# Second graph layer of a two-layer kernel: row bias from masked neighbour scores, and the larger of two exponentials in place of a leaky score

## The chip, the cores and the metric

One core of one Trainium2 chip. The time is the device time of one execution in microseconds (us); lower is better. Its engines: TensorE (PE; PEld is its weight load), VectorE (DVE), ScalarE (ACT), GpSimd (POOL), and SyncE (SP), which issues most DMAs.

## The reference, cut to what matters

`x` is 16 batches of 512 nodes with 256 features, `adj` a 512x512 graph that all batches share. Layer 0 is attention with 8 heads of 32, masked by `adj`, with residual and layer norm. Layer 1 is a graph attention layer of one head, `F1 = 128`, again with residual and norm. The change touches the scores of layer 1 alone:

```python
h = jnp.einsum('bnf,fo->bno', X, W)
att_self = jnp.einsum('bno,od->bnd', h, a[0])
att_neigh = jnp.einsum('bno,od->bnd', h, a[1])
e = att_self + jnp.swapaxes(att_neigh, 1, 2)
e = jax.nn.leaky_relu(e, ALPHA)                 # ALPHA = 0.2
e = e + NEG * (1.0 - adj)[None, :, :]           # NEG = -1e9
alpha = jax.nn.softmax(e, axis=-1)
out = jnp.einsum('bij,bjo->bio', alpha, h)
return jnp.concatenate([out, h], axis=-1)
```

## The kernel before

All engines run their own instruction stream; semaphores (`wait(engine, semaphore, count)`, `.then_inc`) order them. The work is a pipeline over batches. Iteration `b` holds the attention of batch `b` (the main batch), the projections of batch `b + 1` (`a` in the code) and layer 1 of batch `b - 1` (`c`); its last part, the second norm, falls into the iteration after. Iterations 0, 1, 15 and 16 are written out, 2 to 14 are a hardware loop. Iteration 0 has no layer 1 and iteration 16 nothing but layer 1, so that 15 iterations have both a main batch and a layer 1.

An iteration has 16 steps `u`, one for each head and half of the 512 query rows. In each step:

- PE (L551 to L561) transposes the normalized probabilities of step `u` into `pt_bank` (`probs_transposed`, L349: two groups of four, `s` = 0 and 1); in even steps it multiplies two heads' transposed probabilities with `v_heads` (`pv_pair`, L357); it forms the scores four steps ahead into `s_bank` (`scores`, L339), which waits for DVE's mask one step before those. Then comes what `beside` holds for this step.
- DVE (L894 to L908) masks the scores three steps ahead and takes their row minimum (`mask`, L727; two per step, the reciprocal of the row sum, L735, between them), then does what `beside` holds, then copies the second half of `pt_bank` to `pt` (`pt_second`, L739), and every fourth step the low part of the attention output (`ot_low`, L744).
- ACT (L691 to L702) copies the first half (`pt_first`, L590), every fourth step the high part (`ot_high`, L605), takes two exponentials two steps ahead (`exponential`, L584), then `beside`.
- POOL (L1035 to L1039) scales the probabilities one step ahead (`normalize`, L935), then `beside`.

PE's transposes of step `u` need both copies of step `u - 1`, since there is one `pt_bank` (L351). "pt(13)" below is a copy of step 13.

The order of all that stands in `beside` is set by a table of step numbers for each engine (`pe_step` L443, `act_step` L638, `dve_step` L843, `pool_step` L991). Within one step the order is that of the `if`s: on DVE and ACT layer 1's edge work comes ahead of the projections (`x`, `q`, `k`) and of the residual.

Layer 1's edges: PE forms `h` with four more columns, among them the self score times -ALPHA, the self score times 1 - ALPHA and minus the neighbour score (L835). In step 6 it spreads minus the neighbour score over all rows into the bank `m2` (L485). For each of the four row tiles ACT takes two parts of the leaky score from `m2` (`edge_parts`, L595), an affine one into `edge` and a Relu into `edge_relu`, which is `p1t` before its use; POOL subtracts them (`leaky`, L971); DVE adds the mask and takes the row minimum (`edge_mask`, L768); ACT takes the exponential with its row sum (L673). PE transposes the tile (`p1_transposed`, L391; step 12 tiles 0 and 1, step 14 tiles 2 and 3), ACT copies it to `p1t` (L689), and PE multiplies (`pv1`, L396).

Beside this in the middle of an iteration stand the projections of the next batch: PE's `q0` (step 7), `k0` (8), `q1` and `k1` (9) alternate between the banks `m0` and `m1`; the product in a bank waits until DVE has taken the low part of the one before (`qk_low`, L714), so `k1` waits for the `k_lo` of `k0`, in DVE's step 9 (L510 to L512).

## Time and profile before

| | |
|---|---|
| median of 3 runs | 1055.97 us (1055.89 to 1057.04) |
| the profiled execution: time, span | 1057.88 us, 1056.1 us |
| busy share of the span | PE 93%, DVE 74%, ACT 72%, POOL 65% |
| one batch in the timeline (from ACT's copy of `h` at 300.95 to the next at 362.82) | 61.87 us |

The span runs from the first to the last instruction of the profiled execution, the time also holds what lies around it. Busy shares are means over the whole; the profile's other views give, for a stretch, each engine's busy time, and in the timeline each instruction's start, its duration and, in brackets, the idle time ahead of it on its engine with the engine and tile that ended it. Times in the timeline are us from the start of the span.

### The profile page before, as it was taken

What the parts mean: (1) busy time and instruction counts of PE and PEld (TensorE: products, weight loads), DVE (VectorE), ACT (ScalarE), POOL (GpSimd) and SP (SyncE); (2) the same over time, 40 slices, a digit from 0 to 9 for tenths busy, and PEclk for the clock granted to TensorE, in tenths of its full rate; (3) what the DMA queues carried; (4) which work ended last, traced back from release to release, by engine and by line L of the source; (5) the groups of instructions that cost most, each with busy time, mean ns of one, the idle gap of its engine ahead of it and who ended that gap; (6) DMA issues with size and microseconds to landing.
All of it is one profiled execution on the core that took longest, in us unless ns stands there. A gap on an engine that the chain in (4) does not pass through costs nothing.

```text
span 1056.1 us, 25829 instructions
## 1 busy us (share of the span) xinstructions
PE 983.1 (93%) x7184; PEld 756.5 (72%) x7184; DVE 785.6 (74%) x2264; ACT 759.3 (72%) x1829; POOL 683.7 (65%) x1022
## 2 busy tenths in 40 slices
PE   5798999989999999999999999999999999999874
PEld 4576777767777777777777777787777768777563
DVE  5677786877878788787878878687887868778733
ACT  3566876858777686877868687786868768686833
POOL 1535657676676767667676766767676676767754
PEclk8799999999999999999999999999999999999986
DMA  7222051402315140231514124150411415031000
GB/s 190 69 55 67 22 120 42 115 8 72 85 40 119 40 97 23 69 90 40 119 34 96 29 63 96 40 119 23 101 35 56 103 40 119 20 98 42 21 21 20
DMA packets 50255, 70.14 MB, mean 66 GB/s; under 512 B 7344, under 2 KB 25392, under 8 KB 50224
## 3 DMA queue, kind: packets, MB, share of 16 engines
q1 hardware_dynamic: 49840, 68.71, 25.9%
q0 software_dynamic: 384, 1.05, 0.4%
q8 instruction: 15, 0.25, 0.1%
q14 instruction: 16, 0.13, 0.0%
HBM read 11.01 MB, written 8.39 MB: 18 GB/s over the span
## 4 chain that ended last, share of the span: by engine, by line
PE 71%; DVE 9%; issue 9%; SPq 4%; ACT 3%; DMA 2%; POOL 1%; DVEq 1%; ACTq 0%; POOLq 0%
PE o_bank L369 22%; PE pt_bank L353 15%; PE s_bank L346 10%; PE m L319 5%; PE m L321 4%; PE m L320 4%; SPq L249 4%; PE m L399 3%; PE m L482 3%; PE m L393 2%; DVE pt L742 2%; ACT probs L587 2%; DVE probs L731 2%; PE m L489 1%; DMA k_stack<-k_hi 1%
## 5 line engine op out<-in xcount | busy, mean ns | idle before, releaser
L939 POOL TENSOR_SCALAR probs<-probs,rden 128x512 f32<-128x512 f32 x512 | 374.9, 745 | 260.6 <-DVE rden L737 256.1
L731 DVE CUSTOM_DVE_ANT_0 probs<-s_bank,mask 128x512 f32<-128x512 f32 x512 | 349.0, 682 | 92.6 <-PE s_bank L346 80.0
L587 ACT ACTIVATE probs<-probs,row_min 128x512 f32<-128x512 f32 x512 | 367.9, 727 | 13.7 <-DVE row_min L731 13.7
L353 PE MATMUL pt_bank<-ident,probs 128*128 128x128 f32 x2048 | 275.1, 275 | 15.0 <-DVE pt L742 9.1
L353 PEld LDWEIGHTS pt_bank<-ident,probs 128*128 128x128 f32 x2048 | 233.1, 141 | 34.6 <-POOL probs L939 20.6
L369 PE MATMUL o_bank<-pt,v_heads 128*32 128x256 f32 x2048 | 246.7, 383 | 0.0
L593 ACT COPY pt<-pt_bank 128x512 f32<-128x512 f32 x256 | 151.6, 592 | 110.3 <-PE pt_bank L353 109.6
L346 PE MATMUL s_bank<-k_stack,q_stack 96*128 96x512 f32 x512 | 194.4, 454 | 28.7 <-DMA k_stack<-k_hi 15.1
L742 DVE COPY pt<-pt_bank 128x512 f32<-128x512 f32 x256 | 175.2, 684 | 11.2 <-PE pt_bank L353 10.7
L369 PEld LDWEIGHTS o_bank<-pt,v_heads 128*32 128x32 f32 x2048 | 108.3, 110 | 98.4 <-issue 22.0
L346 PEld LDWEIGHTS s_bank<-k_stack,q_stack 96*128 96x128 f32 x512 | 81.4, 191 | 93.4 <-issue 58.6
L973 POOL TENSOR_TENSOR edge<-edge,p1t 128x512 f32<-128x512 f32 x64 | 83.2, 1302 | 53.4 <-ACT p1t L602 53.4
L587 ACT ACTIVATION_READ_ACCUMULATOR probs<-probs,row_min 128x1 f32 x512 | 102.1, 199 | 0.0
L611 ACT CAST ot_hi<-o_bank 128x256 fp32r<-128x256 f32 x64 | 23.9, 373 | 88.0 <-PE o_bank L369 87.2
L737 DVE RECIPROCAL rden<-den 128x2 f32<-128x2 f32 x256 | 41.6, 163 | 52.3 <-ACT probs L587 50.3
L399 PEld LDWEIGHTS m<-h,p1t 128*128 128x128 f32 x512 | 63.5, 196 | 4.4 <-ACT p1t L689 2.0
L399 PE MATMUL m<-h,p1t 128*128 128x128 f32 x512 | 64.4, 280 | 1.4 <-ACT p1t L689 1.4
L771 DVE CUSTOM_DVE_ANT_0 edge<-edge,mask 128x512 f32<-128x512 f32 x64 | 53.7, 842 | 13.7 <-POOL edge L973 13.7
L748 DVE TENSOR_TENSOR ot_lo<-o_bank,ot_hi 128x256 fp32r<-128x256 f32 x64 | 27.0, 422 | 43.6 <-ACT ot_hi L611 43.6
L319 PE MATMUL m<-xt_hi,qkv_hi 128*128 128x512 f32 x128 | 52.2, 408 | 3.5 <-DVE xt_lo L711 3.5
L321 PE MATMUL m<-xt_hi,qkv_lo 128*128 128x512 f32 x128 | 50.5, 395 | 0.0
L320 PE MATMUL m<-xt_lo,qkv_hi 128*128 128x512 f32 x128 | 50.4, 393 | 0.0
(85 smaller groups left out, 1449.7 us busy)
## 6 DMA issues: line engine op xcount, KB each, us to landing
q_stack<-q_hi SPq DMA_DIRECT2D x128, 128.0 KB, 2.3
k_stack<-k_hi SPq DMA_DIRECT2D x124, 128.0 KB, 2.3
x_in<-in_x_dram SPq DMA_DIRECT2D x16, 512.0 KB, 3.4
q_stack<-q_lo SPq DMA_DIRECT2D x64, 128.0 KB, 2.3
out_dram<-z SPq DMA_DIRECT2D x16, 512.0 KB, 3.0
k_stack<-k_lo SPq DMA_DIRECT2D x60, 128.0 KB, 2.3
probs<-in_adj_dram SPq DMA_DIRECT2D x1, 1024.0 KB, 6.9
k_stack<-k_hi POOLq DMA_DIRECT2D x4, 128.0 KB, 4.9
```

The lines of the kernel that those rows point to most:

```text
L319: nc.tensor.matmul(dst, hi_w, hi_x, start=first, stop=False)
L320: nc.tensor.matmul(dst, hi_w, lo_x, start=False, stop=False)
L321: return nc.tensor.matmul(dst, lo_w, hi_x, start=False, stop=last)
L346: nc.tensor.matmul(s_bank[:, s, :], q_stack[:, head, q_tile], k_stack[:, head, :], start=True, stop=True).then_inc(scores_done, 1)
L353: mm = nc.tensor.transpose(pt_bank[:, s, kt, :], probs[:, u % RING, s, kt * P:(kt + 1) * P], ident[:, :])
L369: mm = nc.tensor.matmul(o_bank[row:row + DH, 0:HALF], v_heads[:, kt, (head + k) * DH:(head + k + 1) * DH], pt[:, (u + k) % RING, kt, :], s ...
L399: mm = nc.tensor.matmul(bank[:, i * P:(i + 1) * P], p1t[:, 2 * half + i, kt * P:(kt + 1) * P], h[:, kt, 0:O1], start=(kt == 0), stop=(kt = ...
L587: nc.scalar.activation(p, p, ACT.Exp, bias=row_min[:, u % RING, s:s + 1], scale=-1.0, accum_out=den[:, u % RING, s:s + 1]).then_inc(exp_do ...
L593: nc.scalar.copy(pt[:, u % RING, :, 0:P], pt_bank[:, 0, :, :]).then_inc(pt0_done, 1)
L731: nc.vector.tensor_tensor_reduce(probs[:, u % RING, s, :], s_bank[:, s, :], mask0[:, 2 * (u // H) + s, :], 1.0, TOP, ALU.add, ALU.min, row ...
L742: nc.vector.tensor_copy(pt[:, u % RING, :, P:2 * P], pt_bank[:, 1, :, :]).then_inc(pt1_done, 1)
L939: nc.gpsimd.tensor_scalar(p, p, rden[:, u % RING, s:s + 1], 1.0, ALU.mult, ALU.mult).then_inc(normed, 1)
```

## The change

The leaky score is never formed. Since the exponential rises and leaky relu is the larger of `e` and `ALPHA * e`, the exponential of the leaky score is the larger of two exponentials.

- DVE adds the mask to minus the neighbour score, straight from `m2`, with the row minimum (`edge_mask`); after the fourth tile it works out from the four minima the row maximum of the leaky score and the two biases, in four instructions on 128x4 elements (`edge_biases`). The columns of `h` now hold the self score and ALPHA times it.
- ACT takes two exponentials per tile, one with scale -1 into `edge`, one with scale -ALPHA into `edge_slow`, which is `p1t` (`edge_powers`). It reads `m2` no more.
- DVE takes the larger of the two, with the row sum (`edge_best`), in a scalar_tensor_tensor with an accumulated output.
- POOL's `leaky` is gone.
- PE waits, ahead of its first transpose of step 12, for `edges_masked` in place of `edges_done`, as the reader of `m2`.

The step tables move with it. Two semaphores go, two come (`edge_small`, `edges_raised`).

```diff
--- before
+++ after
@@ -113,6 +113,7 @@
         edge_min = sb("edge_min", [P, T])
+        edge_top = sb("edge_top", [P, 4, T])
         den1 = sb("den1", [P, T])
@@ -120,7 +121,7 @@
-        edge_relu = p1t
+        edge_slow = p1t
@@ -518,7 +519,7 @@
                         wait(pe, p1_done, 4 * c + 1)
-                        wait(pe, edges_done, 4 * c + 4)
+                        wait(pe, edges_masked, 4 * c + 4)
                         p1_transposed(0, m2)
@@ -592,15 +593,15 @@
-            def edge_parts(c, t):
-                wait(act, neigh_done, c + 1)
-                wait(act, h_copied, 2 * c + 2)
-                nc.scalar.activation(edge[:, t, :], m2[:, :], ACT.Identity, bias=h[:, t, O1:O1 + 1], scale=ALPHA)
+            def edge_powers(c, t):
+                wait(act, edge_small, 4 * c + 4)
                 wait(act, pv1_done, 2 * c)
-                nc.scalar.activation(edge_relu[:, t, :], m2[:, :], ACT.Relu, bias=h[:, t, O1 + 1:O1 + 2],
-                                     scale=ALPHA - 1.0).then_inc(edges_done, 1)
+                nc.scalar.activation(edge_slow[:, t, :], edge[:, t, :], ACT.Exp, bias=edge_top[:, 3, t:t + 1],
+                                     scale=-ALPHA)
+                nc.scalar.activation(edge[:, t, :], edge[:, t, :], ACT.Exp, bias=edge_top[:, 2, t:t + 1],
+                                     scale=-1.0).then_inc(edges_raised, 1)
@@ -637,10 +638,9 @@
                 "x1t0": 4, "x1t1": 4, "h": 5, "x0": 6, "x1": 6,
-                "edge0": 6, "edge1": 7, "edge2": 9, "edge3": 10,
+                "edge0": 10, "edge1": 11, "edge2": 12, "edge3": 13,
                 "q0": 7, "k0": 8, "q1": 9, "k1": 9,
-                "exp0": 11, "exp1": 11, "p1t0": 12, "p1t1": 12,
-                "exp2": 13, "exp3": 13, "p1t2": 14, "p1t3": 14,
+                "p1t0": 12, "p1t1": 12, "p1t2": 14, "p1t3": 14,
             }
@@ -667,11 +667,7 @@
                             if u == act_step[f"edge{t}"]:
-                                edge_parts(c, t)
-                            if u == act_step[f"exp{t}"]:
-                                wait(act, edges_masked, 4 * c + t + 1)
-                                nc.scalar.activation(edge[:, t, :], edge[:, t, :], ACT.Exp, bias=edge_min[:, t:t + 1],
-                                                     scale=-1.0, accum_out=den1[:, t:t + 1]).then_inc(p1_done, 1)
+                                edge_powers(c, t)
                     if has_next:
@@ -767,9 +763,27 @@
-                wait_apart(dve, dve_passed, leaky_done, 4 * c + t + 1)
-                nc.vector.tensor_tensor_reduce(edge[:, t, :], edge[:, t, :], mask1[:, t, :], 1.0, TOP,
+                wait_apart(dve, dve_passed, neigh_done, c + 1)
+                nc.vector.tensor_tensor_reduce(edge[:, t, :], m2[:, :], mask1[:, t, :], 1.0, TOP,
                                                ALU.add, ALU.min, edge_min[:, t:t + 1]).then_inc(edges_masked, 1)
+            def edge_biases(c):
+                wait(dve, edges_masked, 4 * c + 4)
+                wait(dve, h_copied, 2 * c + 2)
+                best, top, fast, slow = (edge_top[:, i, :] for i in range(4))
+                nc.vector.tensor_tensor(best, h[:, :, O1], edge_min[:, :], ALU.subtract).then_inc(edge_small, 1)
+                wait(dve, edge_small, 4 * c + 1)
+                nc.vector.scalar_tensor_tensor(top, best, ALPHA, best, ALU.mult, ALU.max).then_inc(edge_small, 1)
+                wait(dve, edge_small, 4 * c + 2)
+                nc.vector.tensor_tensor(fast, h[:, :, O1], top, ALU.subtract).then_inc(edge_small, 1)
+                nc.vector.tensor_tensor(slow, h[:, :, O1 + 1], top, ALU.subtract).then_inc(edge_small, 1)
+            def edge_best(c, t):
+                wait_apart(dve, dve_passed, edges_raised, 4 * c + t + 1)
+                nc.vector.scalar_tensor_tensor(edge[:, t, :], edge[:, t, :], 1.0, edge_slow[:, t, :], ALU.mult, ALU.max,
+                                               accum_out=den1[:, t:t + 1]).then_inc(p1_done, 1)
@@ -831,7 +845,7 @@
             for k in range(C):
-                for col, (part, factor) in enumerate(((0, -ALPHA), (0, 1 - ALPHA), (1, -1.0), (1, 0.0))):
+                for col, (part, factor) in enumerate(((0, 1.0), (0, ALPHA), (1, -1.0), (1, 0.0))):
                     nc.vector.tensor_scalar(w1[:, k, O1 + col:O1 + col + 1], w1_a[:, part, k:k + 1], factor, None, ALU.mult)
@@ -842,7 +856,7 @@
                 "left0": 0, "left1": 1, "residual1": 3, "moments1": 3,
-                "edge0": 9, "edge1": 11, "edge2": 12, "edge3": 13, "rden0": 14, "rden1": 15,
+                "edge0": 7, "edge1": 8, "edge2": 9, "edge3": 9, "best0": 11, "best1": 12, "best2": 13, "best3": 14, "rden0": 14, "rden1": 15,
                 "x0": 7, "x1": 7, "q0": 8, "k0": 9, "q1": 10, "k1": 10, "v0": 11, "v1": 12,
@@ -863,6 +877,10 @@
                                 edge_mask(c, t)
+                                if t == T - 1:
+                                    edge_biases(c)
+                            if u == dve_step[f"best{t}"]:
+                                edge_best(c, t)
                         for half in range(2):
@@ -968,11 +986,6 @@
-            def leaky(c, t):
-                wait(pool, edges_done, 4 * c + t + 1)
-                nc.gpsimd.tensor_tensor(edge[:, t, :], edge[:, t, :], edge_relu[:, t, :], ALU.subtract
-                                        ).then_inc(leaky_done, 1)
             def add_bo(b, half):
@@ -990,7 +1003,7 @@
                 "x_bo0": 0, "v2": 0, "norm0": 1, "late_norm0": 2, "norm1": 3, "x_bo1": 4,
-                "v3": 5, "late_norm1": 6, "leaky0": 7, "leaky1": 8, "leaky2": 9, "leaky3": 11,
+                "v3": 5, "late_norm1": 6, 
                 "z_right": 12, "v0": 13, "v1": 14,
@@ -1008,9 +1021,6 @@
                             first_norm(c, 1)
-                        for t in range(T):
-                            if u == pool_step[f"leaky{t}"]:
-                                leaky(c, t)
                         if u == pool_step["z_right"]:
```

The hunk of the semaphores' names is left out.

VectorE, step 9, before, from the second mask's pair of rows on (`ISA` is the masked score with its minimum, the row under it reads the minimum out):

```order
L731 ISA probs,row_min<-s_bank,mask 128x512
L731 ISA row_min 128x1
L771 ISA edge,edge_min<-edge,mask 128x512
L771 ISA edge_min 128x1
L716 SCALAR_TENSOR_TENSOR k_lo<-m,bias_k,k_hi 128x512
L742 COPY pt<-pt_bank 128x4x128
```

And in the changed kernel:

```order
L727 ISA probs,row_min<-s_bank,mask 128x512
L727 ISA row_min 128x1
L767 ISA edge,edge_min<-m,mask 128x512
L767 ISA edge_min 128x1
L767 ISA edge,edge_min<-m,mask 128x512
L767 ISA edge_min 128x1
L775 TENSOR_TENSOR edge_top<-h,edge_min 128x4
L777 SCALAR_TENSOR_TENSOR edge_top<-edge_top 128x4
L779 TENSOR_TENSOR edge_top<-h,edge_top 128x4
L780 TENSOR_TENSOR edge_top<-h,edge_top 128x4
```

Ahead of `k_lo` there are now two neighbour scores and the four small bias instructions, where one masked score stood.

VectorE, step 14, before, from the second mask on:

```order
L731 ISA probs,row_min<-s_bank,mask 128x512
L731 ISA row_min 128x1
L777 RECIPROCAL rden<-den 128x2
L757 TENSOR_TENSOR y<-m,x_bo 128x512
L763 BN_STATS stats<-y 128x6 x2
L766 BN_AGGR moments<-stats 128x2 x2
L742 COPY pt<-pt_bank 128x4x128
```

And in the changed kernel, where `edge,den<-edge,p1t` is `edge_best` of tile 3:

```order
L727 ISA probs,row_min<-s_bank,mask 128x512
L727 ISA row_min 128x1
L785 SCALAR_TENSOR_TENSOR edge,den<-edge,p1t 128x512
L791 RECIPROCAL rden<-den 128x2
L753 TENSOR_TENSOR y<-m,x_bo 128x512
L759 BN_STATS stats<-y 128x6 x2
L762 BN_AGGR moments<-stats 128x2 x2
L738 COPY pt<-pt_bank 128x4x128
```

The last of the four stands ahead of the residual `y`; before, step 14 had none.

ScalarE, from the softmax exponentials of step 12 on, before (`L689` copies the first two transposed tiles, `L673` are the edge exponentials of tiles 2 and 3):

```order
L587 ACTIVATE probs,den<-probs,row_min 128x512 x2
L689 COPY p1t<-m 128x512 x2
L593 COPY pt<-pt_bank 128x4x128
L587 ACTIVATE probs,den<-probs,row_min 128x512 x2
L673 ACTIVATE edge,den<-edge,edge_min 128x512 x2
L593 COPY pt<-pt_bank 128x4x128
```

And in the changed kernel, where `p1t<-edge,edge_top` and `edge<-edge,edge_top` are the two exponentials of a tile:

```order
L588 ACTIVATE probs,den<-probs,row_min 128x512 x2
L601 ACTIVATE p1t<-edge,edge_top 128x512
L603 ACTIVATE edge<-edge,edge_top 128x512
L685 COPY p1t<-m 128x512 x2
L594 COPY pt<-pt_bank 128x4x128
L588 ACTIVATE probs,den<-probs,row_min 128x512 x2
L601 ACTIVATE p1t<-edge,edge_top 128x512
L603 ACTIVATE edge<-edge,edge_top 128x512
```

Tile 2's pair is now ahead of the copies and of the `pt` copy of step 13, and tile 3's is where the two exponentials of tiles 2 and 3 were.

## Rows read from the trace of the kernel before

Step 9 begins on DVE at 313.16, step 12 on ACT at 326.79.

**Rows 1.** The page's first lines: span, engine, busy time, share.

```profile
span 1056.1 us, 25829 instructions
...
PE 983.1 (93%) x7184; PEld 756.5 (72%) x7184; DVE 785.6 (74%) x2264; ACT 759.3 (72%) x1829; POOL 683.7 (65%) x1022
```

**Rows 2.** Busy us (instructions) of PE, PEld, DVE, ACT, POOL by stretch.

```profile
315.00:319.00 4.00, 4.00 (x23) 3.21 (x22) 3.58 (x10) 4.00 (x10) 2.13 (x2) 1.00 0.00 0
...
sum 64.00, PE 62.21 PEld 48.70 DVE 49.75 ACT 48.74 POOL 43.45; mean PE 3.89 PEld 3.04 DVE 3.11 ACT 3.05 POOL 2.72
```

**Rows 3.** Groups of instructions: GpSimd's leaky subtraction.

```profile
L973 POOL TENSOR_TENSOR edge<-edge,p1t 128x512 f32<-128x512 f32 x64 | 83.2, 1302 | 53.4 <-ACT p1t L602 53.4
```

**Rows 4.** DVE timeline, steps 7 and 8 (start, us, what, [idle]).

```profile
306.28 1.29 DVE L711 TENSOR_TENSOR xt_lo<-m,xt_hi 128x512 fp32r<-128x512 f32 x2 [0.66 <-ACT xt_hi L574]
...
311.57 0.75 DVE L716 SCALAR_TENSOR_TENSOR q_lo<-m,bias_q,q_hi 128x512 fp32r<-128x512 f32 x1 [0.78 <-ACT q_hi L581]
```

**Rows 5.** DVE timeline, step 9.

```profile
314.13 0.69 DVE L731 CUSTOM_DVE_ANT_0 probs<-s_bank,mask 128x512 f32<-128x512 f32 x1
...
314.75 0.74 DVE L771 CUSTOM_DVE_ANT_0 edge<-edge,mask 128x512 f32<-128x512 f32 x1
...
315.42 0.74 DVE L716 SCALAR_TENSOR_TENSOR k_lo<-m,bias_k,k_hi 128x512 fp32r<-128x512 f32 x1
```

**Rows 6.** DVE timelines, small dependent instructions: prologue, and in the loop.

```profile
19.42 0.29 DVE L830 CUSTOM_DVE_ANT_0 x1t<-w,x1t 128x128 f32<-128x128 f32 x1
...
19.75 0.29 DVE L830 CUSTOM_DVE_ANT_0 x1t<-w,x1t 128x128 f32<-128x128 f32 x1
...
300.46 0.17 DVE L737 RECIPROCAL rden<-den 128x2 f32<-128x2 f32 x1 [0.70 <-ACT probs L587]
300.71 0.69 DVE L731 CUSTOM_DVE_ANT_0 probs<-s_bank,mask 128x512 f32<-128x512 f32 x1
```

**Rows 7.** PE timeline, step 9: first product of k1.

```profile
316.64 0.40 PE L319 MATMUL m<-xt_hi,qkv_hi 128*128 128x512 f32 x1
```

**Rows 8.** ACT timeline, steps 12 and 13.

```profile
328.53 0.37 ACT L611 CAST ot_hi<-o_bank 128x256 fp32r<-128x256 f32 x1 [1.17 <-PE o_bank L369]
...
330.22 1.13 ACT L689 COPY p1t<-m 128x512 f32<-128x512 f32 x2
331.25 0.59 ACT L593 COPY pt<-pt_bank 128x512 f32<-128x512 f32 x1
...
333.15 0.71 ACT L673 ACTIVATE edge<-edge,edge_min 128x512 f32<-128x512 f32 x1
333.76 0.20 ACT L673 ACTIVATION_READ_ACCUMULATOR edge<-edge,edge_min 128x1 f32 x1
```

**Rows 9.** DVE timeline, steps 14 and 15.

```profile
333.29 0.17 DVE L737 RECIPROCAL rden<-den 128x2 f32<-128x2 f32 x1
333.54 0.69 DVE L731 CUSTOM_DVE_ANT_0 probs<-s_bank,mask 128x512 f32<-128x512 f32 x1
...
334.24 0.67 DVE L757 TENSOR_TENSOR y<-m,x_bo 128x512 f32<-128x512 f32 x1
...
335.96 0.69 DVE L742 COPY pt<-pt_bank 128x512 f32<-128x512 f32 x1
...
337.26 0.67 DVE L731 CUSTOM_DVE_ANT_0 probs<-s_bank,mask 128x512 f32<-128x512 f32 x1
```

**Rows 10.** PE timeline, steps 14 and 15.

```profile
332.61 1.04 PE L353 MATMUL pt_bank<-ident,probs 128*128 128x128 f32 x8
...
336.87 1.04 PE L353 MATMUL pt_bank<-ident,probs 128*128 128x128 f32 x8
337.66 0.82 PE L346 MATMUL s_bank<-k_stack,q_stack 96*128 96x512 f32 x2
```

**Rows 11.** PE timeline of the tail: first layer-2 transposes.

```profile
1037.24 1.11 PE L393 MATMUL m<-ident,edge 128*128 128x128 f32 x4 [5.53 <-ACT edge L673]
```

**Rows 12.** DVE timeline of the tail: the slowest masked score.

```profile
1036.06 1.74 DVE L771 CUSTOM_DVE_ANT_0 edge<-edge,mask 128x512 f32<-128x512 f32 x1
```

More of the change, by code:

```diff
@@ L192, in gat_kernel @@
         neigh_done = sem("neigh_done")
-        edges_done = sem("edges_done")
-        leaky_done = sem("leaky_done")
         edges_masked = sem("edges_masked")
+        edge_small = sem("edge_small")
+        edges_raised = sem("edges_raised")
         p1_done = sem("p1_done")
```

## The prediction

> **What bounds the kernel.** First the page's busy shares: TensorE is busy for 93% of the 1056.1 us span, VectorE for 74%, ScalarE for 72%, GpSimd for 65% [rows 1]. TensorE is the bound, and its own work is not touched. Then busy time by stretch over one batch (its period is 61.87 us): sixteen stretches of 4 us hold 62.21 us of PE in 64, so that only 1.8 us per batch is idle, and in the middle of the batch, where the changed work lies, a stretch has 4.00 of 4 us of PE, while DVE has 3.58 and ACT 4.00 [rows 2]. So work taken off ACT or GpSimd there buys nothing by itself. What can move the time is a product that TensorE waits for and now gets later. The rest was read in the timelines of DVE, ACT and PE of that batch, step by step. All times below are of that batch. A slot is the distance between two starts on an engine.
>
> **What goes away.** GpSimd loses four subtractions of 1302 ns each per batch, 5.2 us [rows 3]. It is not the bound, and they go from steps 7 to 11, where the stretch shown has no idle time of PE: worth nothing. ACT loses per batch eight reads of the matmul bank and four exponentials with sums, and gets eight exponentials without sums. The old exponential's accumulator read starts 0.61 us after it, and the exponential itself lasts 0.71 [rows 8]; without a read I take a slot of 0.61, bounds 0.59 (the duration of a copy) and 0.71. Twelve passes become eight, so ACT gains some 2.5 us per batch: off steps 6, 7 and 9, where nothing waits for ACT that is not waiting for TensorE anyway. But its edge work now stands in steps 10 to 13, and this is not free.
>
> **VectorE, steps 7 and 8.** A masked neighbour score enters ahead of xt_lo and one ahead of q_lo. DVE waits there for ACT, 0.66 and 0.78 us [rows 4], and a mask slot is 0.62 [rows 5], so both go into the gaps: nothing. Without that cover q0 and q_lo would come 0.6 us later each; q0 starts right behind xt_lo, so that is 0.6 us per batch at PE if ACT's part came early.
>
> **VectorE, step 9: a new wait.** Before, one masked edge score (slot 0.67) stood between the step's second mask, 314.13, and k_lo, 315.42 [rows 5]. Now two neighbour scores and the four small bias instructions stand there. The scores: 314.75 + 0.62 + 0.69 puts the end of the second at 316.06. A small instruction that waits on one ahead: from reciprocal to mask the loop's slot is 0.25; bounds 0.17, its own duration, and 0.33, the spacing of dependent instructions in the prologue [rows 6]. I take 0.25, being the same loop with its register waits. 0.1 to start, three times 0.25 and 0.1 for the fourth, which waits for nothing, give k_lo at about 316.85 instead of 315.42, done 0.74 later at 317.6. TensorE's k1 product reuses the bank m1 that k_lo reads and starts now at 316.64 [rows 7]. So PE waits **0.95 us** (bounds 0.6 and 1.25). Behind k1 stand v0 and all attention steps, so it is lost; 15 batches less the last, which has no k1 but waits in the same step for the masks and the copy of pt behind the same instructions.
>
> **ScalarE and VectorE, steps 12 to 15: a second new wait.** In step 12 ACT runs in time with TensorE: ot_hi started at 328.53 after a wait of 1.17 us for the o_bank product [rows 8]. Its exponentials end at 330.22. Before, the two copies to p1t came next, and pt(13) at 331.25. Now edge2, two exponentials, stands ahead of the copies: all behind it comes 1.22 later, pt(13) at 332.47, done 0.59 later at 333.05. TensorE's transposes of step 14 started at 332.61 [rows 10] and need that copy: 0.45 us late. After pt(13) come the softmax exponentials of step 13, and behind them edge3. Before, from pt(13) to the first edge exponential was 1.90 us [rows 8]; now 332.47 + 1.90 = 334.37, and edge3's two end 0.61 + 0.71 later at 335.7.
>
> On DVE two things follow. The reciprocal of step 14, at 333.29 before [rows 9], needs those later exponentials and comes about 1.2 later at 334.5; the mask after it at 334.75 (the same 0.25 behind it as in [rows 9]). Then best3, in this order ahead of the residual and of pt(14), waits for edge3 until 335.75. Its cost is not in the trace: an fp32 two-tensor pass between SBUF tiles had a slot of 0.67 [rows 5]; below it lies the score mask's 0.62 [rows 5], above it the slowest of that kind, 1.74 beside GpSimd [rows 12]. I take 0.67, the same shape with nothing new on GpSimd beside it. The residual then starts at about 336.45 instead of 334.24 and pt(14) at 338.2 instead of 335.96, **2.2 us** later [rows 9]. TensorE's step 15 begins by nature at 336.87 [rows 10], plus 0.45; its second transposes need pt(14), done 0.69 later at 338.9, and its second score product needs the mask after pt(14), which before ended at 337.93 (337.26 + 0.67) [rows 9] and held it already (it closes the pair of 0.82 that begins at 337.66 [rows 10]). That mask is 2.2 later, so PE leaves step 15 2.2 us late. The 0.45 us is inside this.
>
> best0 to best2 take the places of the old edge masks at the same slot, and cost nothing while DVE has gaps behind them; their cover is DVE's wait for ot_hi in step 12.
>
> **The sum.** Per batch 0.95 + 2.2 = 3.15 us at TensorE. Steps 0 to 5, which hold most of PE's 1.8 us of idle time, are chained to TensorE's own products and move with it: no recovery. Fifteen iterations have both a main batch and a previous one: 47 us. Less 1 us for the last, whose step 13 has no more masks. In the tail, TensorE waits 5.53 us for the first exponential, until 1037.24 [rows 11]. There GpSimd's 1.3 us and the contended masks go, and from the start of that wait at 1031.7 four masks, the biases, two exponentials and best0 stand in a row: 2.5 + 0.9 + 1.2 + 0.75 = 5.35, thus 1037.1: even. The profiled span of 1056.1 becomes 1102. The run that was profiled took 1057.88, which is 1.8 more than its span; the median of the runs is 1055.97, and with 46 us on top the forecast is **1102 us**. With the small instructions, the exponentials and best at the low ends a batch loses about 2.5 us (1093), at the high ends some 3.9 (1114).
>
> **Rivals.** *A. best takes twice its slot, 0.67 us more.* It reads two fp32 tiles from SBUF and keeps a sum beside; if the engine needs a second pass for that, the slot doubles. Against it: the old masked edge score also reads two such tiles and keeps a minimum, in 0.67 [rows 5]; for it: that is another instruction. Only best3 lies on the path, best0 to best2 have gaps: 15 times 0.67 = 10 us more, 1112 us. The Trainium skill, "Vector Engine (DVE) Microarchitecture Reference", section 7, says that the scalar-tensor-tensor form with two SBUF sources that are not bf16 runs at half throughput, both read ports being taken; by that rule it is this rival, and no row shows that form here.
>
> *B. Only the wait of step 9 is real.* If pt(13) is not needed at 332.6, or ACT catches up (it has 2.5 us less to do), the chain through edge3 stays hidden: 15 times 0.95, 1070 us. Against it: ACT's start in step 12 is set by TensorE, so no lead carries over.
>
> *C. Faster.* The place is step 9 and step 14, and the point at which it decides is whether k_lo is done by 316.64 and best3's input by 334.2. If the small instructions issue back to back, and ScalarE enters step 12 a microsecond early, no new wait arises; TensorE's idle 1.8 us per batch, part of it behind DVE and GpSimd, could then shrink by half with ACT 2.5 us and GpSimd 5.2 us lighter: 15 times 0.9, 1042 us. For it speak the shares, DVE at 74% having room on average; against it the timelines, where DVE and ACT have no room in these very steps.
>
> *D. No change*, all new work hidden and no wait shortened: 1056.
>
> **Chances.** Forecast 0.61, A 0.13, B 0.12, C 0.10, D 0.04. About 0.2% (2 us) is what a measurement of this kernel can tell from nothing. Faster only in C: 0.10; same in D: 0.04; slower in the forecast, A and B: 0.86. The range takes in the bounds of the costs, A, and the upper part of what lies between B and the forecast (one wait whole, the other half): 1076 to 1118.
>
> **What would show it.** In the changed profile: a new wait of PE in the q/k products for DVE's k_lo, about 0.9 us, 14 times; a wait of PE's transposes for ACT's pt copy, about 0.4 us, and for DVE's pt copy, about 1 us; a wait of DVE's best3 for ACT of about 0.9 us; a period of 65.0 us. PE's share falls to about 89%. best at a mean of 0.7 to 0.75 us says the forecast, at 1.3 says A. PE's middle steps without idle time, or a period under 62 us, would make it wrong.

## The result, and the profile after

The changed kernel takes 1119.7 us (median of 4 runs, 1118.33 to 1120.56) against 1056.51 us for the one before (4 runs, 1055.89 to 1057.38): a ratio of 1.060, with a 95% interval of 1.058 to 1.062. It is slower, 63 us by the medians. The forecast had been 46 us more, with a range up to 1118. The profiled execution took 1119.72 us with a span of 1117.9 us, 61.8 more than the span of before; the accounts below are made against this span.

The page's first lines and its row of the instruction queue, which answer to [rows 1]:

```profile
span 1117.9 us, 25879 instructions
...
PE 1006.3 (90%) x7184; PEld 763.1 (68%) x7184; DVE 834.9 (75%) x2456; ACT 720.0 (64%) x1701; POOL 598.4 (54%) x958
...
q14 instruction: 77, 0.63, 0.2%
```

ScalarE is 39 us lighter and GpSimd 85 us, and the kernel is slower all the same: TensorE fell from 93% to 90% of a longer span. Its own busy time grew too, by 23 us, with the same number of instructions; some 8.5 us of this are stretches of lower clock, a part that the prediction does not have and that is taken up below. The last row is another: the queue that brings in instruction code moved 77 packets and 0.63 MB, where the same row of the page of before says 16 and 0.13 MB.

**Step 9.** DVE's timeline at the end of the step (start, us, instruction, idle time ahead of it), which answers to [rows 5]:

```profile
323.79 0.69 DVE L767 CUSTOM_DVE_ANT_0 edge<-m,mask 128x512 f32<-128x512 f32 x1
...
324.40 0.69 DVE L767 CUSTOM_DVE_ANT_0 edge<-m,mask 128x512 f32<-128x512 f32 x1
...
325.13 0.16 DVE L775 TENSOR_TENSOR edge_top<-h,edge_min 128x4 f32<-128x4 f32 x1
325.32 0.16 DVE L777 SCALAR_TENSOR_TENSOR edge_top<-edge_top 128x4 f32<-128x4 f32 x1
325.52 0.16 DVE L779 TENSOR_TENSOR edge_top<-h,edge_top 128x4 f32<-128x4 f32 x1
325.60 0.15 DVE L780 TENSOR_TENSOR edge_top<-h,edge_top 128x4 f32<-128x4 f32 x1
325.68 0.74 DVE L712 SCALAR_TENSOR_TENSOR k_lo<-m,bias_k,k_hi 128x512 fp32r<-128x512 f32 x1
```

The dependent small instructions start 0.19 and 0.20 us apart, not 0.25. **Steps 14 and 15** on the same engine, which answer to [rows 9]:

```profile
344.38 0.17 DVE L733 RECIPROCAL rden<-den 128x2 f32<-128x2 f32 x1 [0.59 <-ACT probs L588]
...
345.71 0.92 DVE L785 SCALAR_TENSOR_TENSOR edge<-edge,p1t 128x512 f32<-128x512 f32 x1 [0.38 <-ACT edge L603]
346.57 0.08 DVE L785 DVE_READ_ACCUMULATOR edge<-edge,p1t 128x1 f32 x1
346.57 0.15 DVE L791 RECIPROCAL rden<-den 128x2 f32<-128x2 f32 x1
346.65 0.67 DVE L753 TENSOR_TENSOR y<-m,x_bo 128x512 f32<-128x512 f32 x1
...
348.37 0.69 DVE L738 COPY pt<-pt_bank 128x512 f32<-128x512 f32 x1
...
353.39 0.69 DVE L727 CUSTOM_DVE_ANT_0 probs<-s_bank,mask 128x512 f32<-128x512 f32 x1 [2.39 <-PE pt_bank L354]
```

DVE waits for the softmax exponentials, then for the edge exponential, and best3 costs 0.86 us until the next work starts (0.92, less the overlap) where 0.67 had been taken. The last row is the top of DVE's hardware loop; more on it below. ScalarE's rows behind this, which answer to [rows 8]:

```profile
340.17 0.71 ACT L601 ACTIVATE p1t<-edge,edge_top 128x512 f32<-128x512 f32 x1
340.78 0.71 ACT L603 ACTIVATE edge<-edge,edge_top 128x512 f32<-128x512 f32 x1
341.40 1.05 ACT L685 COPY p1t<-m 128x512 f32<-128x512 f32 x2
342.34 0.59 ACT L594 COPY pt<-pt_bank 128x512 f32<-128x512 f32 x1
```

An exponential without a sum takes a slot of 0.61, as taken, and the copy of pt(13) stands behind two of them. What TensorE makes of it, from its timeline, answering to [rows 7, 10]:

```profile
326.48 0.50 PE L320 MATMUL m<-xt_hi,qkv_hi 128*128 128x512 f32 x1 [0.63 <-DVE k_lo L712]
...
343.07 1.06 PE L354 MATMUL pt_bank<-ident,probs 128*128 128x128 f32 x8 [0.36 <-ACT pt L594]
...
347.36 0.60 PE L354 MATMUL pt_bank<-ident,probs 128*128 128x128 f32 x4
349.21 0.63 PE L354 MATMUL pt_bank<-ident,probs 128*128 128x128 f32 x4 [1.25 <-DVE pt L738]
349.72 0.50 PE L347 MATMUL s_bank<-k_stack,q_stack 96*128 96x512 f32 x1
350.40 0.50 PE L347 MATMUL s_bank<-k_stack,q_stack 96*128 96x512 f32 x1 [0.17 <-DVE row_min L727]
...
361.26 0.63 PE L354 MATMUL pt_bank<-ident,probs 128*128 128x128 f32 x4 [0.57 <-DVE pt L738]
```

The waits that the prediction named are there: for k_lo, for ACT's copy of pt(13), for DVE's copy of pt(14). The sure measure of what they cost is how far the same instruction lies behind its place of before, since earlier losses move everything in a batch alike:

| instruction of the batch | before | after | difference | grown by |
|---|---|---|---|---|
| DVE, xt_lo of step 7 | 306.28 [rows 4] | 315.32 | 9.04 | |
| PE, k1's first product, step 9 | 316.64 [rows 7] | 326.48 | 9.84 | 0.80 |
| PE, transposes of step 14 | 332.61 [rows 10] | 343.07 | 10.46 | 0.62 |
| PE, transposes of step 15 | 336.87 [rows 10] | 347.36 | 10.49 | 0.03 |
| DVE, pt(14) | 335.96 [rows 9] | 348.37 | 12.41 | 1.92 |

The two waits cost 0.80 + 0.62 + 0.03 + 1.92 = 3.37 us per batch, against 3.15 forecast. But the period, from ACT's copy of h to the next, is about 66.0 us in most batches (65.92 to 66.26) where it was 61.88, and 66.9 in four. So 4.12 less 3.37, 0.75 us, is lost in each pass of the loop on something else, and 0.9 more in those four batches. The last batch with a k1 agrees: the same waits lie in it and no top of the loop, and it lost 3.38.

**The 0.75 us: instruction code for DVE's loop.** Of the waits grouped by engine and releaser, two rows of DVE end at the first mask of the loop body:

```profile
DVE probs L727 <- PE pt_bank L354: 19.5, 8, 2.6
...
DVE probs L727 <- issue: 9.7, 4, 2.6
```

Eight times and four, 12 idle stretches of 2.4 us on average, one for each of 12 passes of the loop. The releaser named is no cause: PE had finished that product long before, and in four of the stretches the profile names none. TensorE feels only 0.75 us of each, most of it at the wait of 361.26 above; the rest falls beside work that it has at hand. With 61 more packets and 0.50 MB on the instruction queue than before, it is 5 packets and 42 KB per pass. Experiments 1, 6, 7, 9 and 10 test this. The Trainium skill, "Runtime: NRT & Kernel Launch", section "Instruction fetch mechanics", says that most engines hold two blocks of 256 instructions, fetched ahead in sequence, and that a taken branch to code outside them stops the engine until it is fetched. The trace agrees in the stop, 2.3 to 2.6 us per pass; no run here shows the size of the blocks.

**The 0.9 us in four batches: TensorE's clock.** Busy time by stretch around the wait of step 15 in one of them (busy us and instructions of PE, PEld, DVE, ACT and POOL, then the granted clock, the DMA share and GB/s):

```profile
414.00:416.00 2.00, 0.79 (x5) 0.61 (x5) 1.93 (x8) 2.00 (x5) 0.05 (x1) 1.00 0.00 0
416.00:418.00 2.00, 1.83 (x11) 1.55 (x11) 1.01 (x4) 0.31 (x2) 1.31 (x2) 0.83 0.02 8
418.00:420.00 2.00, 2.00 (x11) 2.00 (x11) 0.58 (x1) 0.00 (x0) 0.00 (x0) 0.50 0.02 4
420.00:422.00 2.00, 2.00 (x16) 1.46 (x16) 2.00 (x10) 0.59 (x1) 1.61 (x3) 0.82 0.00 0
422.00:424.00 2.00, 2.00 (x16) 1.27 (x13) 1.42 (x5) 0.89 (x3) 1.36 (x2) 1.00 0.02 4
```

PE stood still for 1.25 us up to 415.21 and for 0.17 more before 416.40. Then the granted clock fell from 1.00 to 0.50, which is the level of 1.2 GHz, and was back at 422. Summed over the stretches, 2 x (0.17 + 0.50 + 0.18) = 1.7 us of TensorE's work are lost; the period shows 0.9 of it, the rest lies over the wait that DVE's late loop causes: in experiment 1, where that wait is gone, such a batch has 66.9 us against 65.24, the whole 1.7. The trace of before has no such fall in a batch. Five such falls, these four and one in the last iteration, make 8.5 of the 23 us by which TensorE's busy time grew. The rest of that growth they do not explain: experiment 3, in which no batch has a fall, still shows 996.1 us, 13 more than before.

**The last iteration**, 52.67 us against 47.43, lost 5.24. TensorE waits there for pt behind the two neighbour scores and the biases, then for ScalarE's pt behind the edge exponentials and the copies, then for DVE's pt behind best3:

```profile
1052.16 1.07 PE L354 MATMUL pt_bank<-ident,probs 128*128 128x128 f32 x4 [1.64 <-DVE pt L738]
...
1067.00 1.07 PE L354 MATMUL pt_bank<-ident,probs 128*128 128x128 f32 x8 [1.33 <-ACT pt L594]
...
1073.12 0.63 PE L354 MATMUL pt_bank<-ident,probs 128*128 128x128 f32 x4 [1.40 <-DVE pt L738]
```

At the first place before had 0.47 us, at the others nothing, and it had a wait of 0.58 us earlier in the iteration that is gone: 1.17 + 1.33 + 1.40 - 0.58 = 3.3 us. Behind the 1.64 us the granted clock was 0.55 and 0.60 for two stretches of 2 us, which is 1.7 more.

**The account.** The first two batches +2.1 and +2.5; 11 regular ones 11 x 3.37 = 37.1; the loop's code 11 x 0.75 = 8.3; the clock 4 x 0.9 = 3.6; the last batch with a k1, +3.4; the last iteration +5.2; the start -0.6. Together 61.6 of the 61.8 us. The tail is even, 27.0 us after the last copy of h against 27.2.

### The profile page after: what moved, and what is told of

It is laid out like the page before. It is cut to its first block, busy times and chain, and to the rows that moved or that the text cites. A ratio compares the mean times of both kernels' runs of the same rounds, so it can differ in the third digit from the quotient of the medians.

```text
span 1117.9 us, 25879 instructions
## 1 busy us (share of the span) xinstructions
PE 1006.3 (90%) x7184; PEld 763.1 (68%) x7184; DVE 834.9 (75%) x2456; ACT 720.0 (64%) x1701; POOL 598.4 (54%) x958
## 3 DMA queue, kind: packets, MB, share of 16 engines
q0 software_dynamic: 384, 1.05, 0.4%
## 4 chain that ended last, share of the span: by engine, by line
PE 49%; DVE 18%; issue 16%; ACT 11%; SPq 2%; DVEq 1%; DMA 1%; POOL 1%; ACTq 1%; POOLq 0%
PE o_bank L370 17%; PE pt_bank L354 10%; PE s_bank L347 5%; ACT probs L588 5%; PE m L320 3%; PE m L400 3%; DVE probs L727 3%; PE m L483 3%; PE m L321 3%; PE m L322 3%; DVE pt L738 2%; SPq L250 2%; DVE edge L767 2%; DVE y L753 2%; ACT edge L603 2%
## 5 line engine op out<-in xcount | busy, mean ns | idle before, releaser
L957 POOL TENSOR_SCALAR probs<-probs,rden 128x512 f32<-128x512 f32 x512 | 354.6, 705 | 444.8 <-DVE rden L733 440.1
L354 PE MATMUL pt_bank<-ident,probs 128*128 128x128 f32 x2048 | 279.4, 276 | 43.9 <-DVE pt L738 32.2
L594 ACT COPY pt<-pt_bank 128x512 f32<-128x512 f32 x256 | 150.1, 586 | 150.6 <-PE pt_bank L354 150.2
L347 PE MATMUL s_bank<-k_stack,q_stack 96*128 96x512 f32 x512 | 199.4, 457 | 29.4 <-DVE row_min L727 16.9
L738 DVE COPY pt<-pt_bank 128x512 f32<-128x512 f32 x256 | 175.1, 684 | 14.7 <-PE pt_bank L354 9.5
L785 DVE SCALAR_TENSOR_TENSOR edge<-edge,p1t 128x512 f32<-128x512 f32 x64 | 58.1, 908 | 23.4 <-ACT edge L603 23.4
L400 PEld LDWEIGHTS m<-h,p1t 128*128 128x128 f32 x512 | 68.0, 208 | 4.3 <-ACT p1t L685 2.0
L400 PE MATMUL m<-h,p1t 128*128 128x128 f32 x512 | 69.3, 294 | 1.4 <-ACT p1t L685 1.4
L767 DVE CUSTOM_DVE_ANT_0 edge<-m,mask 128x512 f32<-128x512 f32 x64 | 42.6, 686 | 11.1 <-PE m L490 11.1
```

The lines of the kernel that those rows point to most:

```text
L347: nc.tensor.matmul(s_bank[:, s, :], q_stack[:, head, q_tile], k_stack[:, head, :], start=True, stop=True).then_inc(scores_done, 1)
L354: mm = nc.tensor.transpose(pt_bank[:, s, kt, :], probs[:, u % RING, s, kt * P:(kt + 1) * P], ident[:, :])
L400: mm = nc.tensor.matmul(bank[:, i * P:(i + 1) * P], p1t[:, 2 * half + i, kt * P:(kt + 1) * P], h[:, kt, 0:O1], start=(kt == 0), stop=(kt = ...
L594: nc.scalar.copy(pt[:, u % RING, :, 0:P], pt_bank[:, 0, :, :]).then_inc(pt0_done, 1)
L738: nc.vector.tensor_copy(pt[:, u % RING, :, P:2 * P], pt_bank[:, 1, :, :]).then_inc(pt1_done, 1)
L957: nc.gpsimd.tensor_scalar(p, p, rden[:, u % RING, s:s + 1], 1.0, ALU.mult, ALU.mult).then_inc(normed, 1)
```

## The experiments

The theory after the result had four parts, each in time that TensorE waits: the step 9 biases, ScalarE's order in steps 12 and 13, best3 in step 14, and the loop's code. The rivals were that one of them stands for all (remove it and all is well), that best is slow in itself, or that what one gives back the next takes. Times are medians; each ratio is to the kernel before in the same set, with its 95% interval; the period is that of the regular batches.

**1. The loop moved, the work unchanged.** 40 memsets of one element each, into a tile of their own, ahead of all of DVE's work:

```diff
+        pad = sb("pad", [P, 40])
...
+            for i in range(40):
+                nc.vector.memset(pad[:, i:i + 1], 0.0)
```

> The changed kernel with 40 more DVE instructions (a one-element memset each, into a tile of its own) at the very start of DVE's stream, where DVE is idle for 5.4 us anyway. Theory F (code loading): at the top of the hardware loop DVE has 12 times an idle stretch of 2.3 to 2.6 us ahead of its first mask, and the instruction queue moved 77 packets where it moved 16 before; the loop's instructions no longer lie within what the engine holds, because they are 13 more and begin 13 later. Moved on by 40, they lie well again: the 12 stretches go, the instruction queue comes back to about 20 packets, and the time falls by 12 to 14 us, to about 1106 us. The Trainium skill, Runtime: NRT & Kernel Launch, section Instruction fetch mechanics, says that an engine holds two blocks of 256 instructions and that a taken branch to a target outside them waits for a fetch. Rival G: the stretch is a true wait, for TensorE's transposes as the timeline names it, or comes with the loop body being longer wherever it lies: then nothing changes, 1120 us.

1110.65 us, ratio 1.051 (1.047 to 1.054), period 65.24. The page's row of the instruction queue:

```profile
q14 instruction: 17, 0.14, 0.0%
```

The idle stretches at the loop's top are gone, and 40 more instructions make the kernel 9 us faster. The mechanism is confirmed and its size was over-estimated: of each 2.4 us TensorE feels 0.76. Three batches still have 66.9 us, with the clock at 0.5.

**2. The biases behind k_lo.** The same four instructions, called after step 9's k_lo:

```diff
-                                if t == T - 1:
-                                    edge_biases(c)
...
+                    if has_prev and u == dve_step["edge3"]:
+                        edge_biases(c)
```

> The changed kernel with the four small bias instructions behind k_lo in DVE's step 9 in place of ahead of it. Theory W1: TensorE's k1 waits because k_lo stands behind them and a second neighbour score; without the four (0.67 us from the first to k_lo with the wait ahead) the wait of 0.6 to 0.9 us per batch shrinks to 0.1 to 0.2, 14 batches: 1119.7 - 9 = about 1110 us. Rival: what is taken from k_lo is given back at once by the copy of pt and the next masks, which stand behind the biases all the same: 1118 to 1120.

1107.95 us, 1.049 (1.045 to 1.052), period 65.25. TensorE's timeline lists no wait for k_lo any more; k1's first product starts 15.83 us behind ACT's copy of h, where it was 16.49 in the changed kernel and 15.70 before. That is 0.75 us of the period from the move of 0.55 us of DVE work. What was lost in step 9 was lost for good, and comes back when the wait goes.

**3. ScalarE's exponentials earlier.** Only the steps of edge1 to edge3 are changed:

```diff
-                "edge0": 10, "edge1": 11, "edge2": 12, "edge3": 13,
+                "edge0": 10, "edge1": 10, "edge2": 11, "edge3": 11,
```

> The changed kernel with ACT's edge pairs in steps 10, 10, 11, 11 in place of 10, 11, 12, 13, where ACT's timeline has idle time of 1.45 us ahead of pt(11) and 1.35 us ahead of ot_hi. Theory W2a: the wait of steps 14 and 15 is mostly ACT's order: pt(13) and the exponentials behind edge2, edge3 behind those, best3 waiting for edge3. Then TensorE's 0.5 us wait for pt(13) and DVE's waits for edge3 and for the exponentials of step 13 go, and what is left is best3's own slot of 0.85 us: 1.4 us less per batch, 15 batches, about 1098 us. Rival W2b: it is DVE's sheer work in steps 11 to 14 (best at 0.85 us beside the rest), and ACT only follows: less than 5 us gained, 1115 or more.

1087.77 us, 1.031 (1.027 to 1.035), period 64.1: 32 us less, the largest part by far and more than expected. In TensorE's timeline the same places as in the rows 347.36 to 350.40 above (one batch later) now read:

```profile
404.27 1.21 PE L354 MATMUL pt_bank<-ident,probs 128*128 128x128 f32 x8
405.36 0.49 PE L347 MATMUL s_bank<-k_stack,q_stack 96*128 96x512 f32 x1
406.04 0.50 PE L347 MATMUL s_bank<-k_stack,q_stack 96*128 96x512 f32 x1 [0.18 <-DVE row_min L727]
```

The wait for pt(14) is gone though best3 still stands ahead of it, and with it the falls of the clock in the batches. So the second wait was mainly that of ScalarE's order, which held back DVE's reciprocal and best3 at once. The last iteration keeps a wait as long as the changed kernel's 1.64 us, and here no fall of the clock follows it (1.00 in every stretch of 2 us up to 1050):

```profile
1022.39 0.63 PE L354 MATMUL pt_bank<-ident,probs 128*128 128x128 f32 x4 [1.63 <-DVE pt L738]
```

**4. best earlier too.** On top of experiment 3:

```diff
-                "edge0": 7, "edge1": 8, "edge2": 9, "edge3": 9, "best0": 11, "best1": 12, "best2": 13, "best3": 14, "rden0": 14, "rden1": 15,
+                "edge0": 7, "edge1": 8, "edge2": 9, "edge3": 9, "best0": 11, "best1": 11, "best2": 12, "best3": 13, "rden0": 14, "rden1": 15,
```

> As the one before, and DVE's four larger-of-two passes in steps 11, 11, 12, 13 in place of 11, 12, 13, 14, so that step 14 has the load of the kernel before. Theory W2a: the last 0.85 to 1 us per batch of the second wait goes too: 13 to 15 us below the run with ACT alone, about 1085 us. Rival W2b: steps 11 and 12 are now overfull on DVE and hold up the copies of pt: no better than with ACT alone, about 1098.

1082.2 us, 1.026 (1.022 to 1.030), period 63.8. Only 5.6 us less, where 13 to 15 had been expected. The expectation counted best3's whole slot as lost in step 14; once ScalarE was early, TensorE waited only 0.18 us there, so there was no more to give back than that and its like.

**5. All of it together.** Experiments 1, 2 and 4 in one kernel.

> The three edits and the 40 added DVE instructions together: ACT's pairs in steps 10, 10, 11, 11, DVE's larger-of-two passes in 11, 11, 12, 13, the small bias instructions behind k_lo. With ACT and DVE moved the run was at 1082.2, period 63.8 us against 61.9 before. Taking k_lo ahead of the biases took 0.7 us off the period, the 40 instructions 0.8: if the three causes are apart, the period is 62.3 and the time about 1061. If they cover one another (a batch that is no longer held up in step 9 is held up later), it stays above 1068.

1064.58 us, 1.008 (1.005 to 1.010), period 62.32. The parts add up: 63.8, less 0.75 of experiment 2, less 0.76 of experiment 1, gives 62.29.

**6 and 7. The loop of the kernel before, moved.** 14 and 28 memsets at the same place in the kernel before, whose loop body is shorter.

> The kernel before with 14 more one-element memsets at the start of DVE's stream; nothing else. Theory F (where the loop's instructions lie): its loop is 13 instructions shorter than the changed one's, so that only a narrow range of starts makes it lie badly; by the counts of the built programs 14 or 28 falls into it if the changed kernel at 0 does and at 40 does not. If it does: 12 idle stretches of over 2 us at the top of DVE's loop, about 77 packets in the instruction queue, and about 10 us more, 1066. If not: 16 or 17 packets and 1056. Rival (the length of the body alone): 16 packets and 1056 with 14 and with 28.

> As the one before, with 28 more instructions in place of 14. Theory F: one of the two, or neither if the narrow range lies between, shows the stretches and about 77 packets and 1066; the rival says 1056 for both.

1054.51 and 1056.06 us (one run each), 16 instruction packets in both, no idle stretches. If there is a place where the shorter body is hit, these two do not stand on it. That one of the two would be hit, as experiment 6 expected, did not come true. They say nothing for the code theory and nothing against it, and led to experiments 9 and 10, where the body is made as long as the changed kernel's.

**8. The neighbour scores spread out.** On top of experiment 5, edge2's mask from step 9 to step 8:

```diff
-                "edge0": 7, "edge1": 8, "edge2": 9, "edge3": 9, "best0": 11, "best1": 11, "best2": 12, "best3": 13, "rden0": 14, "rden1": 15,
+                "edge0": 7, "edge1": 8, "edge2": 8, "edge3": 9, "best0": 11, "best1": 11, "best2": 12, "best3": 13, "rden0": 14, "rden1": 15,
```

> As the first of this call, and the third masked neighbour score moved from DVE's step 9 to step 8, where DVE has 0.84 us of idle time ahead of ot_lo: k_lo then has one score ahead of it, as in the kernel before. TensorE's wait for k_lo goes wholly: 0.1 to 0.4 us per batch less than the first, 1056 to 1059. Were ACT and GpSimd, now lighter by 2.5 and 5.2 us per batch, worth anything to TensorE, it would fall below 1054; I expect not.

1059.66 us (12 runs), 1.0029 (1.0014 to 1.0044), period 61.88: that of the kernel before to a hundredth. All the added work is now hidden, and the work taken from ScalarE and GpSimd still buys nothing: TensorE's waits in a batch are the ones of before, in place and size, but for one of 0.15 us (0.22, 0.26, 0.41 and 0.75 us against 0.23, 0.26, 0.41 and 0.74). What is left over is in the last iteration, 50.12 us against 47.43, with waits for DVE's copies of pt of 1.05 and 1.20 us where before had 0.47 and 0.58:

```profile
994.26 1.09 PE L355 MATMUL pt_bank<-ident,probs 128*128 128x128 f32 x4 [1.05 <-DVE pt L741]
```

Around it the granted clock was 0.95, 0.50 and 0.69 in three stretches of 2 us, from 992 to 998. So 2 x (0.05 + 0.50 + 0.31) = 1.7 of these 2.7 us are the clock again, and not the waits themselves.

**9 and 10. The kernel before with a loop as long as the changed one's, at two places.** Waits that are already satisfied lengthen the body in step 10 by 17 instructions; memsets ahead place it. Experiment 9 has 17 of these (421 instructions ahead of the loop and 287 in it, by the counts of the program; the changed kernel has 417 and 283, and four more in the body that the trace shows as accumulator reads), experiment 10 has 57:

```diff
+        pad = sb("pad", [P, 17])
...
+            for i in range(17):
+                nc.vector.memset(pad[:, i:i + 1], 0.0)
...
+                        if has_late and u == 10:
+                            for _ in range(34):
+                                dve.wait_ge(consts_done, 2)
```

> The kernel before with 17 satisfied waits more in DVE's loop body (step 10) and 17 memsets at the start of its stream, so that its loop begins and ends at the same place as the changed kernel's, without any of the change's work. Theory F (the loop's place and length together): 12 idle stretches of over 2 us at the top of DVE's loop, about 77 packets in the instruction queue, and 8 to 12 us more than before, about 1067. Rival: the stretch belongs to the change's own waits: 16 packets, 1057 to 1058.

> The same lengthened loop of the kernel before, begun 40 instructions later (57 memsets ahead). Theory F: no stretches, 17 packets, 1057 to 1058, that is 8 to 12 us below the one before. If only the length counts: as the one before, about 1067.

Experiment 9 took 1067.65, 1068.88 and 1070.35 us, ratio 1.011 (1.007 to 1.016), period 62.88; a fourth execution of it took 2272 us, which nothing here explains, and is left out. DVE's timeline at the top of the loop, and the instruction queue:

```profile
337.19 0.69 DVE L745 COPY pt<-pt_bank 128x512 f32<-128x512 f32 x1
340.45 0.69 DVE L734 CUSTOM_DVE_ANT_0 probs<-s_bank,mask 128x512 f32<-128x512 f32 x1 [2.57 <-PE pt_bank L354]
```

```profile
q14 instruction: 77, 0.63, 0.2%
```

Experiment 10, with 40 instructions more and the same body, took 1057.92 us (10 runs), 1.0007 (0.9987 to 1.0026), period 61.9. The same place of its timeline, and its queue:

```profile
337.03 0.69 DVE L745 COPY pt<-pt_bank 128x512 f32<-128x512 f32 x1
337.79 0.69 DVE L734 CUSTOM_DVE_ANT_0 probs<-s_bank,mask 128x512 f32<-128x512 f32 x1
```

```profile
q14 instruction: 17, 0.14, 0.0%
```

So the stretch needs nothing of the change's arithmetic. It comes with the length and the place of the loop's body in DVE's instructions, 12 times a run at 2.55 to 2.84 us, and in the kernel before it costs some 12 us, about 1 us per pass.

**11 and 12. Spending GpSimd's free time.** With GpSimd lighter, its late normalisation could move out of TensorE's way, on top of experiment 8 (11) and, as the control, in the kernel before (12):

```diff
-                "x_bo0": 0, "v2": 0, "norm0": 1, "late_norm0": 2, "norm1": 3, "x_bo1": 4,
-                "v3": 5, "late_norm1": 6, 
+                "x_bo0": 0, "v2": 0, "norm0": 1, "late_norm0": 7, "norm1": 3, "x_bo1": 4,
+                "v3": 5, "late_norm1": 9, 
```

> The kernel with everything spread (1059.7, period 61.9 as before), and on GpSimd the second norm in steps 7 and 9 in place of 2 and 6, into the idle time that the subtractions left. In steps 2 to 5 TensorE still waits for probs from GpSimd (0.26 us) and for DVE (0.42 and 0.75 us) per batch. If GpSimd's load there sets them, the first goes and part of the others: 4 to 10 us less, 1050 to 1056. If DVE and ACT set them, it stays at 1059.

> The same move of the second norm in the kernel before, where GpSimd's steps 7 to 9 still hold the subtractions: if the room that these leave is what makes the move possible, this gains less than in the other or loses; if the room was there anyway, it gains the same, 4 to 10 us.

Experiment 11 took 1059.59 us (12 runs), 1.0024 (1.0007 to 1.0041), no different from experiment 8. The wait for GpSimd's scaled tile went, and the wait for DVE's pt grew from 0.42 to 0.90 us: one took the other's place. Experiment 12 took 1093.55 us, 1.035 (1.032 to 1.038). TensorE's waits, by releaser (us in total, times, longest), and those of SP's DMA queue:

```profile
PE s_bank L346 <- DMA k_stack<-k_hi: 39.6, 45, 5.6
```

```profile
SPq L297 <- POOL z L968: 390.7, 15, 44.6
```

Before, the first was 15.1 us in 7 waits and the second 150.6 us. The later normalisation holds up the store that waits for it, and the loads of the k stack stand behind that store in SP's queue. In experiment 11 the same move costs nothing. There the store waits longer as well (328.5 us against 152.9 in experiment 8), but the loads still come in time: TensorE's wait for the k stack stays at 14.7 us. That GpSimd's free steps 7 to 11 make this difference is argued, not tested. That is the one thing that GpSimd's relief allowed, and it did not turn into time. None of the twelve is measurably faster than the kernel before.

## Why the prediction was right and wrong

**Right: direction, both places and what they are made of.** Step 9 cost 0.80 us per batch, forecast 0.95. The small instructions start 0.19 and 0.20 apart instead of 0.25, which accounts for most of the 0.15; experiment 2 removed the wait and got 0.75 back. The forecast's own sum has a slip here: 0.1, three times 0.25 and 0.1 behind 316.06 give 317.01 for k_lo and a wait of 1.1 us, not 316.85 and 0.95. The four small instructions took 0.55 us from the first to k_lo. Steps 12 to 15 cost 2.57 us, forecast 2.2. The transposes of step 14 came 0.62 late, of which 0.36 is the wait on ACT (forecast 0.45). Of the 0.37 us by which the whole is larger, 0.19 is best3, 0.86 us a slot where 0.67 had been chosen between 0.62 and 1.74. By experiments 3 and 4, ScalarE's order carries most of it (1.9 us of the period) and best3's place 0.36. The last 0.44 us, which experiment 8 won back, comes from the two neighbour scores that stand together in step 9, and about half of it still lies there: k1's second product stands 16.16 us behind ACT's copy of h in experiment 5 and 15.91 in experiment 8, and only from step 14 on is the difference 0.40. The prediction had priced these two at TensorE's k1 alone; that they cost something in step 14 too was not in its chain.

**Right: what was costed at nothing.** The scores of steps 7 and 8 fit DVE's gaps, and the tail is even. The relief of ScalarE and GpSimd is worth nothing: experiment 8 has the period of before with both of them lighter. That also answers rival C, whose point was that a lighter engine shortens TensorE's idle time. C's 1042 us and D's 1056, with all new work hidden, were both refuted by the time itself; what D describes is nearly reached in experiment 8, by another order.

**The step that failed is "The sum".** It multiplied the waits between engines by 15 and took everything else as unchanged. Two things were not unchanged. DVE's loop body grew from 270 to 283 instructions and began 13 later, and fetching its code now stops DVE in each pass: 8.3 us of the total, over 9 by experiment 1. The new wait of 1.25 us on TensorE was followed in 4 batches, and its like in the last iteration, by a stretch of the granted clock at or near 0.5: 3.6 + 1.7 us. The page of before could have shown neither, but its row of the instruction queue, 16 packets for a kernel with loops, could have raised the question of what a longer body does to it. The term for the last iteration was mis-sized as well: 3.15 less 1 had been taken and 5.24 measured, since three waits of 1.3 to 1.6 us stand there, two of them where TensorE had not waited at all, and the clock fell too. The first two batches together gave 1.7 us less than twice 3.15. Of the 15.8 us between the forecast's 46 and the measured 61.8, code is 8.3, the clock outside the last iteration 3.6, the last iteration 3.1, the larger per-batch waits 12 x 0.22 = 2.6; the first two batches, the start and rounding take back 1.8.

**Rival A**, best at twice its slot, was refuted by the rows. In DVE's timeline of the tail:

```profile
1099.80 0.69 DVE L785 SCALAR_TENSOR_TENSOR edge<-edge,p1t 128x512 f32<-128x512 f32 x1 [0.52 <-ACT edge L603]
```

This is the same instruction on the same shape, with GpSimd idle beside it: 0.69 us, a slot of 0.61, no more than a mask, and so are all four of the tail. The mean of all 64 is 0.91 us, where the prediction had named 0.7 to 0.75 as the sign of the forecast and 1.3 as that of A: it is neither. The rule of the Trainium skill that the prediction named ("Vector Engine (DVE) Microarchitecture Reference", section 7), half throughput with two such sources, is not borne out by this row: here the measurement decides. The other 60 take 0.91 to 0.93 us, and GpSimd works beside every one of them; the last section has more on it. The time by the prediction's rival A, 1112, was nearer to the measured 1119.7 than the forecast was, which shows how little a total says of a mechanism. **Rival B**, only step 9, was refuted by experiment 3: without the ScalarE order 32 us go.

## What to carry to other kernels

When a change is moved about on in-order engines, price it by what stands behind each inserted instruction, not by the work that it adds or removes: here fewer passes on two engines cost 63 us, and a few changed step numbers and one later call gave the waits of the regular batches back, and 40 memsets ahead of the loop the stop for its code. Then count the instructions of each hardware loop's body and those ahead of it, and look at the instruction queue's packets in the page; a jump there (16 to 77) with idle stretches at the loop's top is code being fetched, whatever releaser the profile names. Last, a new wait on a TensorE that was nearly always busy is worth its own length and, at times, a stretch at half the clock behind it.

## What the runs showed of the hardware

- **Fetching a loop's code.** DVE stops for 2.3 to 2.8 us per pass, with 77 instruction packets against 16 or 17, when a body of 283 to 287 instructions has 417 to 421 ahead of it. With 457 to 461 ahead, the same bodies have no stop, nor has a body of 270 with 404, 418 or 432. Which border between blocks decides it was not settled.
- **The granted clock after a wait.** After 1.25 + 0.17 us of idle time on TensorE it fell from 1.00 to about 0.5 in 4 batches of the changed kernel, and in 3 of experiment 1 and 3 of experiment 2, and not in the others with the same waits. In experiment 3, without the 1.25 us, no batch had it. In the last iteration it stood at 0.55 to 0.60 after 1.64 us, stayed at 1.00 after 1.63 us in experiment 3, and fell to 0.50 after 1.05 us in experiment 8. So such a wait is followed by a fall at times; why at these and not at the others stays open.
- **VectorE and GpSimd beside each other.** The elementwise pass of two SBUF tiles takes 0.69 us with GpSimd idle and, in the changed kernel, 0.91 to 0.93 us beside it. GpSimd beside it is not enough for the longer time: in experiment 8, 15 of the same passes take 0.68 us although GpSimd's scaling of the probabilities runs through all of each. GpSimd's own pass stretches more. In the step of best3, its timeline in the changed kernel:

```profile
344.74 1.36 POOL L957 TENSOR_SCALAR probs<-probs,rden 128x512 f32<-128x512 f32 x2 [1.91 <-DVE rden L733]
346.07 0.83 POOL L950 TENSOR_SCALAR v_heads<-v_new 128x256 f32<-128x256 f32 x1
```

The mean of that second operation was 408 ns over the whole kernel before and is 591 ns after, for the same 64 instructions. In the changed kernel, the 28 of them that overlap a pass of best take 0.82 to 0.83 us, and the others 0.40 to 0.42. In experiment 8, where best stands elsewhere, none overlaps and all take 0.40 to 0.41. So the stretching comes with the overlap; it cost nothing here, GpSimd having room. That the two engines contend for SBUF is argued from these durations, and when VectorE is the one to be slowed is open.
